# Attention scores and masks on 64 x 64 quarters of TensorE, rows ordered by sequence and token, value bias moved into the output bias

**Profile.** How to read it: one execution, slowest core, us unless ns; L and a number is a source line. 1 busy time by engine, 2 the same in 40 slices (tenths; PEclk the granted TensorE clock), 3 DMA queues, 4 the chain that set the end, 5 groups by cost and what they waited for, 6 DMA issues and landing times.

```text
span 2646.1 us, 52382 instructions
## 1 busy us (share of the span) xinstructions
PE 2317.3 (88%) x13804; PEld 1781.8 (67%) x13806; DVE 1848.2 (70%) x5236; ACT 926.9 (35%) x1734; POOL 1111.2 (42%) x1511
## 2 busy tenths in 40 slices
PE   4999999966999989999999889999985069999991
PEld 3777777755666669986666567777765057778881
DVE  5888888788788866658888767777766245554445
ACT  3333333311222234442222345444441034444440
POOL 2555555400777600017666033333320766753331
PEclk8999999977999999999999999999995589999995
DMA  7111111101655654546666600000000111211117
GB/s 188 54 50 49 49 49 49 32 1 44 172 172 169 171 148 160 160 133 167 164 168 170 180 16 14 14 15 13 15 7 0 49 55 57 61 54 45 44 45 197
DMA packets 249904, 225.08 MB, mean 85 GB/s; under 512 B 56058, under 2 KB 187076, under 8 KB 249796
## 3 DMA queue, kind: packets, MB, share of 16 engines
q1 hardware_dynamic: 228804, 180.66, 25.2%
q0 software_dynamic: 20992, 43.10, 5.4%
HBM read 144.85 MB, written 78.78 MB: 85 GB/s over the span
## 4 chain that ended last, share of the span: by engine, by line
PE 79%; DMA 7%; DVE 6%; issue 4%; POOL 2%; ACT 1%; SPq 1%; DVEq 0%; POOLq 0%; ACTq 0%
PE ps_a L880 9%; PE ps_s L826 8%; PE ps_c L1029 7%; PE ps_b L1192 5%; PE ps_t L840 4%; PE ps_d L848 3%; PE ps_b L868 3%; PE ps_a L1186 3%; PE ps_s L823 2%; DMA stage<-token_weights 2%; PE ps_c L854 2%; PE ps_s L1045 2%; PE ps_s L927 1%; PE ps_s L926 1%; PE ps_t L926 1%
## 5 line engine op out<-in xcount | busy, mean ns | idle before, releaser
L684 POOL DMA_INDIRECT xs_norm<-routed_results,wqk x192 | 190.6, 993 | 347.5 <-DMA routed_results<-xs_norm 264.1
L651 POOL TENSOR_TENSOR arena<-arena,half_mask 128x512 f32<-128x512 f32 x256 | 261.6, 1043 | 51.3 <-ACT arena L1254 38.1
L1029 PE MATMUL ps_c<-arena,down 128*128 128x512 f32 x528 | 270.9, 596 | 8.1 <-DVE arena L1847 8.0
L673 POOL DMA_INDIRECT routed_rows<-xs_norm,wqk x192 | 197.2, 1027 | 189.4 <-DVE wqk L1761 127.6
L826 PE MATMUL ps_s<-arena 128*128 128x512 f32 x512 | 264.5, 599 | 0.0
L880 PE MATMUL ps_a<-arena 128*128 128x34 f32 x2048 | 246.2, 276 | 10.7 <-ACT arena L1245 5.6
L880 PEld LDWEIGHTS ps_a<-arena 128*128 128x128 f32 x2048 | 240.3, 193 | 21.9 <-issue 17.9
L1310 ACT ACTIVATE arena<-ps_s 128x512 f32<-128x512 f32 x176 | 105.1, 597 | 299.9 <-PE ps_t L928 291.2
L631 POOL TENSOR_TENSOR x_res<-x_res,bias_o 128x128 f32 (+1 forms) x128 | 58.4, 456 | 327.7 <-DVE x_res L1530 327.3
L1512 DVE TENSOR_REDUCE arena<-ps_s 128x16 f32<-128x1024 f32 x128 | 156.8, 1225 | 53.5 <-PE ps_s L826 48.5
L1847 DVE TENSOR_TENSOR arena<-arena,stage 128x512 f32<-128x512 f32 x256 | 175.4, 685 | 22.9 <-DMA stage<-token_weights 22.8
(11 more groups left out here) (363 smaller groups left out, 5883.5 us busy)
## 6 DMA issues: line engine op xcount, KB each, us to landing
stage<-token_weights SPq DMA_DIRECT2D x512, 128.0 KB
routed_rows<-filler SPq DMA_DIRECT2D x64, 256.0 KB, 2.3
xs_norm<-routed_rows SPq DMA_DIRECT2D x64, 256.0 KB, 2.9
routed_results<-xs_norm SPq DMA_DIRECT2D x64, 256.0 KB, 2.0
expert_rows<-filler SPq DMA_DIRECT2D x8, 1161.0 KB
arena<-expert_rows SPq DMA_DIRECT2D x144, 64.5 KB
arena<-in_ctx_dram SPq DMA_DIRECT2D x128, 64.0 KB, 1.8
arena<-expert_results SPq DMA_DIRECT2D x16, 512.0 KB, 5.5
```

Of the source, the lines that this page charges most:

```text
L651: g.tensor_tensor(k_blocks[par][:, b], k_rot[par][:, S * b:S * b + S].unsqueeze(1).to_broadcast([P, HP, S]), half_mask[:].unsqueeze(2).to_ ...
L673: eng.indirect_dma_start(sent_dram, bass.IndirectOffsetOnAxis(ap=row_of[:, n, k:k + 1], axis=0), xs_norm[:, n, :], None).then_inc(m["sent" ...
L684: eng.indirect_dma_start(xs_norm[:, TOP0 * r + k, :], None, back_dram, bass.IndirectOffsetOnAxis(ap=row_of[:, n, k:k + 1], axis=0))\
L1029: t_.matmul(y_ps[:], down[:, c, :], hidden[c % HBUFS], start=(c == 0), stop=(c == C - 1))\
```

**Old kernel.**

| | before |
|---|---|
| time, median of 3 runs | 2652.95 us (2652.52 to 2659.55) |
| profiled execution: its own time / its span | 2647.88 us / 2646.1 us |
| busy: PE / PE weight load / DVE / ACT / POOL | 88% / 67% / 70% / 35% / 42% of the span |
| chain that ended last: PE / DMA / DVE | 79% / 7% / 6% |
| mean granted TensorE clock | 0.936 of full speed |
| stretch 200 to 400 us (attention, layer 0): PE / DVE / ACT / POOL busy | 198.63 / 179.34 / 74.52 / 105.44 us of 200 |
| stretch 1700 to 1900 us (attention, layer 1): PE / DVE / ACT / POOL busy | 195.88 / 147.07 / 98.34 / 72.43 us of 200 |

**Task.**

```python
def _L0_xattn_ref(query, key, value, padding_mask, is_causal, Wq, bq, Wk, bk, Wv, bv, Wo, bo):
    q, k, v = ...            # y = x @ W.T + bias, split in 16 heads of 8
    q = _apply_rotary(q, cos, sin)
    k = _apply_rotary(k, cos, sin)
    scores = jnp.einsum('bhqd,bhkd->bhqk', q, k) / math.sqrt(HEAD_DIM)
    scores = jnp.where(padding_mask[:, None, None, :] == 0, -1000000000.0, scores)
    if is_causal:
        causal = jnp.triu(jnp.ones((s, s), bool), k=1)
        scores = jnp.where(causal[None, None, :, :], -1000000000.0, scores)
    probs = jax.nn.softmax(scores, axis=-1)
    hidden = jnp.einsum('bhqk,bhkd->bhqd', probs, v)
    hidden = hidden.transpose(0, 2, 1, 3).reshape(b, s, HIDDEN)
    return hidden @ Wo.T + bo
...
x = x + jnp.tanh(g_xattn[0]) * _L0_xattn_ref(_layernorm(x, axis=-1), ctx_1024, ctx_1024, mask_BxS2_if1, 1, ...)
x = x + jnp.tanh(g_ffn[0]) * _L0_ffn_ref(...)      # mixture of 64 experts, 6 chosen
x = x + jnp.tanh(g_xattn[1]) * _L1_xattn_ref(...)  # no rotary, no biases but bo; mask given per query and key
x = x + jnp.tanh(g_ffn[1]) * _L1_ffn_ref(...)      # mixture of 8 experts, 2 chosen
```

**Patch.** The rows of the score tile become (sequence, token), its columns (head, key). A score product is now four f32 products of 64 rows by 64 columns by 512, one for each half of the heads and sequence, and the mask is written by four bf16 products of the same shape; they write the two partition halves and the two banks of `ps_s`. `q_halves` goes away: queries and keys stay together in `qk_rot`. The value projection becomes four products (64 tokens by 64 features), the output projection one product in place of four. The value bias is no longer added to the values: its product with the output weights is added to the output bias once. The arrays `masked` and `keep_in` hold the keys of both sequences on all 128 partitions, loaded by one broadcast in layer 0 and by two loads in layer 1. Copying the projected values goes from VectorE to ScalarE, the sum of the rotary terms from VectorE to GpSimd. The order of a TensorE step becomes query and key projections, scores, value projection, turn of the heads' output, turn of the inputs, turn of the probabilities, output projection, values product.

```diff
 HP = HEADS // 2
+V_COLS = 2 * 2 * HD + 2
...
-                    for b in range(2):
-                        eng.dma_start(keep_in[p.parity()][64 * b:64 * b + 64, :],
-                                      keep0_dram[bass.ds(p.times(2, plus=b), 1), :].squeeze(0)
-                                      .partition_broadcast(64)).then_inc(keep, 16)
+                    eng.dma_start(keep_in[p.parity()].rearrange("p b k -> p (b k)"),
+                                  keep0_dram[bass.ds(p.times(P), P)].partition_broadcast(P)).then_inc(keep, 16)
                 else:
-                    eng.dma_start(keep_in[p.parity()], keep1_dram[bass.ds(p.times(P), P), :])\
-                       .then_inc(keep, 16)
+                    for h in range(2):
+                        eng.dma_start(keep_in[p.parity()][S * h:S * h + S],
+                                      keep1_dram[bass.ds(p.times(P), P), :].rearrange("(b q) k -> q b k", b=2))\
+                           .then_inc(keep, 16)
...
             for i in range(2):
-                g.memset(q_halves[i], 0.0).then_inc(s["cleared"], 1)
                 g.memset(v_blocks[i], 0.0).then_inc(s["cleared"], 1)
-                g.memset(masked[i][:], 0.0).then_inc(s["cleared"], 1)
-            eng.wait_ge(s["cleared"], had["cleared"] + 6)
+            eng.wait_ge(s["cleared"], had["cleared"] + 2)
             for i in range(2):
-                for b in range(2):
-                    g.memset(v_blocks[i][64 * b:64 * b + 64, :, b, 2 * HD:2 * HD + 1], 1.0).then_inc(s["cleared"], 1)
-            eng.wait_ge(s["cleared"], had["cleared"] + 10)
+                for j in range(2):
+                    g.memset(v_blocks[i][S * j:S * j + S, :, 4 * HD + j:4 * HD + j + 1], 1.0).then_inc(s["cleared"], 1)
...
                     if L == 0:
+                        need(eng, s["rot_terms"], p.n(3), had["rot_terms"])
+                        need(eng, s["qk_rot"], p.n(2), had["qk_rot"])
+                        g.tensor_tensor(rot_sum, rot_terms[:, 0], rot_terms[:, 1], ALU.add).then_inc(s["rot_sum"], 1)
                         need(eng, s["rot_sum"], p.n(3), had["rot_sum"])
                         need(eng, s["qk"], p.n(1), had["qk"])
                         need(eng, s["k_blocks"], p.times(2, 2), had["k_blocks"])
-                        g.tensor_tensor(k_rot[par], rot_sum[:, 1, :], bias_rot[:, 1].rearrange("p b s -> p (b s)"),
-                                        ALU.add).then_inc(s["k_rot"], 1)
-                        need(eng, s["k_rot"], p.n(3), had["k_rot"])
-                        for half in range(2):
-                            rows = slice(S * half, S * half + S)
-                            g.tensor_tensor(q_halves[par][rows, :, half, :],
-                                            rot_sum[rows, 0, :].rearrange("p (b s) -> p b s", b=2),
-                                            bias_rot[rows, 0], ALU.add).then_inc(s["q_halves"], 1)
-                        need(eng, s["q_halves"], p.times(2, 3), had["q_halves"])
-                    need(eng, s["k_rot"], p.n(3), had["k_rot"])
+                        g.tensor_tensor(qk_rot[par], rot_sum, bias_rot[:].rearrange("p q b s -> p q (b s)"), ALU.add)\
+                         .then_inc(s["qk_rot"], 1)
+                    need(eng, s["qk_rot"], p.n(3), had["qk_rot"])
                     need(eng, s["qk"], p.n(1), had["qk"])
                     need(eng, s["x_new"], p.n(-1), had["x_new"])
                     for b in range(2):
                         g.tensor_tensor(k_blocks[par][:, b],
-                                        k_rot[par][:, S * b:S * b + S].unsqueeze(1).to_broadcast([P, HP, S]),
+                                        qk_rot[par][:, 1, S * b:S * b + S].unsqueeze(1).to_broadcast([P, HP, S]),
                                         half_mask[:].unsqueeze(2).to_broadcast([P, HP, S]), ALU.mult)\
                          .then_inc(s["k_blocks"], 1)
...
+            t.transpose(ps_b[:, 0:P], w_nat[:, 3, :], ident[:]).then_inc(s["w_turned"], 1)
             if L == 0:
-                eng.wait_ge(s["bias_turned"], had["bias_turned"] + 4)
+                t.transpose(ps_b[:, P:2 * P], bias_v[:], ident[:]).then_inc(s["w_turned"], 1)
+                eng.wait_ge(s["bias_turned"], 4)
                 for j in range(4):
                     mm = t.matmul(ps_c[:, j:j + 1], bias_perm[0:1, j // 2, j % 2, :], one[0:1, 0:1],
                                   start=True, stop=True)
                 mm.then_inc(s["w_turned"], 1)
+                eng.wait_ge(s["bias_v_kept"], 2)
+                t.matmul(ps_b[:, 2 * P:3 * P], bias_v[:], wo[:], start=True, stop=True).then_inc(s["w_turned"], 1)
...
+            def scores_of(par):
+
+                quarters = [(h, b) for h in range(2) for b in range(2)]
+
+                def dst(h, b):
+                    return ps_s[S * b:S * b + S, 512 * h:512 * h + 512]
+                for h, b in quarters:
+                    rows = slice(S * h, S * h + S)
+                    t.matmul(dst(h, b), spread[rows, 0, :], masked[par][rows, b, :].unsqueeze(1).to_broadcast([S, HP, S]),
+                             start=True, stop=True, skip_group_check=True)
+                for h, b in quarters:
+                    rows = slice(S * h, S * h + S)
+                    mm = t.matmul(dst(h, b), qk_rot[par][rows, 0, S * b:S * b + S],
+                                  k_blocks[par][rows, b].rearrange("p g k -> p (g k)"), start=False, stop=True,
+                                  skip_group_check=True)
+                mm.then_inc(s["qk"], 1)
 
             def step(p):
                 par = p.parity()
                 if p.has():
-                    need(eng, s["q_halves"], p.times(2, 1), had["q_halves"])
                     need(eng, s["k_blocks"], p.times(2, 1), had["k_blocks"])
-                    need(eng, s["masked"], p.times(2, 1), had["masked"])
+                    need(eng, s["masked"], p.n(1), had["masked"])
                     need(eng, s["shifted"], p.n(), had["shifted"])
+                if p.has(2):
+                    need(eng, s["xc_t"], p.n(3), had["xc_t"])
+                    freed = "rot_terms" if L == 0 else "qk_rot"
+                    need(eng, s[freed], p.n(2), had[freed])
+                    for j in range(4 if L == 0 else 2):
+                        mm = t.matmul(ps_b[:, P * j:P * j + P], wqk[:, j, :], xc_t[par][:, j % 2, :],
+                                      start=True, stop=True)
+                    mm.then_inc(s["projected"], 1)
+                if p.has():
+                    scores_of(par)
+                if p.has(1):
+                    need(eng, s["xc_t"], p.n(2), had["xc_t"])
+                    need(eng, s["v_blocks"], p.times(2, 1), had["v_blocks"])
+                    by_half = wv[:].rearrange("p (c j d) -> p c j d", j=2, d=HD)
                     for b in range(2):
-                        t.matmul(ps_s[:, 512 * b:512 * b + 512], spread[:].rearrange("p a s -> p (a s)"),
-                                 masked[par][:, b, :].unsqueeze(1).to_broadcast([P, HP, S]),
-                                 start=True, stop=True, skip_group_check=True)
-                        mm = t.matmul(ps_s[:, 512 * b:512 * b + 512], q_halves[par][:, b].rearrange("p h s -> p (h s)"),
-                                      k_blocks[par][:, b].rearrange("p g k -> p (g k)"), start=False, stop=True,
-                                      skip_group_check=True)
-                    mm.then_inc(s["qk"], 1)
+                        for j in range(2):
+                            mm = t.matmul(ps_c[S * j:S * j + S, S * b:S * b + S],
+                                          xc_t[p.parity(1)][:, 1, S * b:S * b + S], by_half[:, :, j, :],
+                                          start=True, stop=True)
+                    mm.then_inc(s["v_projected"], 1)
                 if p.has(-2):
                     need(eng, s["heads_out"], p.times(2, -1), had["heads_out"])
                     need(eng, s["x_mid"], p.n(-2), had["x_mid"])
-                    t.transpose(ps_d[:, 0:P], heads_out[par].rearrange("p b g d -> p (b g d)"), ident[:])\
-                     .then_inc(s["heads_turned"], 1)
-                if p.has(-1):
-                    need(eng, s["exp"], p.n(), had["exp"])
-                    need(eng, s["probs_t"], p.n(-1), had["probs_t"])
-                    q = p.parity(-1)
-                    for hp in range(HP):
-                        mm = t.transpose(ps_t[:, P * hp:P * hp + P],
-                                         scores[q][:, hp].rearrange("p b k -> p (b k)"), ident[:])
-                    mm.then_inc(s["p_turned"], 1)
-                if p.has(-2):
-                    need(eng, s["heads_t"], p.n(-1), had["heads_t"])
-                    for b in range(2):
-                        rows = slice(S * b, S * b + S)
-                        for h in range(2):
```

(193 more changed lines are left out.)

19 lines of the change are left out of this document (7 added, 12 removed).

**Predicted.** TensorE was taken to bound both attention stages. Gains of about 0.2 us a pair in layer 0 and 0.35 in layer 1, times 64 pairs each, gave 35 us, plus a little from shorter clearing: 2612 us, range 2555 to 2668.

**Effect.** The kernel now needs 0.74% more time.

| | before | changed |
|---|---|---|
| time, median of 12 runs each, same chip | 2654.26 us (2650.61 to 2661.14) | 2675.31 us (2659.74 to 2684.72) |
| ratio to before | | 1.0074, 95% interval 1.0054 to 1.0094: slower |
| profiled execution: its own time / its span | 2647.88 us / 2646.1 us | 2679.71 us / 2677.9 us |
| mean granted TensorE clock | 0.936 | 0.911 |
| first to last turn of the heads' output, over 63: a pair in layer 0 | 7.18 us (74.6 to 526.8) | 7.40 us (78.8 to 545.1) |

The two attention stages give (7.40 - 7.18 + 7.07 - 6.83) x 63 = 29 us of the 32 us between the profiled executions. From the page of the changed kernel: busy time of each engine, granted clock in 40 slices, and the chain that ended last.

The account below looks back on a forecast made before the run.

Parts of the forecast that it names:

- the score products on quarters would overlap: Attention scores and masks: partial overlap of the four quarters takes them from 2.16 to 1.25 us a pair, 0.9 gained.
- The fear that two passes on the same quarter would hold up the rest: Score products: both passes of an f32 product follow each other on one quarter, others queue, so some overlap is lost.
- the output projection would fall from 0.59 to 0.22 us: Output projection in each attention pair: from 0.59 to about 0.22 us, 0.37 us gained.
- the value projection in four products would cost 0.1 us more: Value projection in each attention pair: gives about 0.1 us of the gain back.
- the new order would leave TensorE idle for about 1.0 us a pair: Before the values product: only 0.22 us of output projection covers ScalarE's copy, some 1.25 us with hand-overs; about 1.0 idle.
- the sum: Per pair of layer 0: 0.9 + 0.37 - 0.1 - 1.0 = about 0.2 us gained.
- 0.2 us of gain a pair in layer 0 and 0.35 us in layer 1: Net gain a pair in the attention stages; layer 1 higher because some 0.15 us of present waits may go.
- a shorter clearing ahead of the stages: Before the attention stages: a little more gain, beyond the 35 us from the pairs.
- quarters that hardly overlap: Scores stay above 2 us, the new gap is unpaid, about 2690 us; strongest way to slower, which had 0.17 overall.
- full overlap: Four score quarters fully side by side: one mask and one product, 1.08 us a pair, and a time near 2570 us.

**Why the forecast of a gain was wrong.**

The main cause: the change shortened TensorE's work, but it also moved value projection, input turns and projections away from between the turn of the probabilities and the values product, where they had hidden ScalarE's copy of 1.01 us. TensorE now stands idle once in every pair, and these holes also lower its clock. With the old order put back, and the quarters and everything else kept, the kernel took 0.9548 of the time before; as changed it takes 1.0074. The order thus costs 5.3 points, about 139 us, against some 119 us that the rest earns. About 47 us of the 139 are lost clock. The new order alone, with scores on the full array, cost 122 us.

Point by point:

- That the score products on quarters would overlap and cost 1.25 us a pair instead of 2.16: right. The chain shows 0.34 + 0.86 = 1.20 us. Eight f32 records of 64 x 64 x 512 take 0.86 us, as long as the two full-width records of a single sequence did, so the four products run fully side by side. The fear that two passes on the same quarter would hold up the rest was unfounded. The Trainium skill, in "TensorE: Matmul & The Clock Gate", Part 3 on packing small matmuls, says that products at different positions of the array run at the same time; the trace agrees, with four of them in 0.86 us.
- That the output projection would fall from 0.59 to 0.22 us: right, 0.22 us with the old order put back. That the value projection in four products would cost 0.1 us more: right in sum. It takes 0.38 us itself against 0.42 before, but with the old order put back the turn behind it takes 0.26 us against 0.11, together 0.11 us more.
- That the new order would leave TensorE idle for about 1.0 us a pair behind the copy: right in kind and size. The hole is 0.88 us in layer 0 (23.7 us in 27 pairs) and 0.98 us in layer 1 (26.9 us in 441/16 pairs), 118.9 us in the whole profile. The values product behind it needs 1.97 instead of 1.71 us, and this restart of 0.26 us a pair stood at nothing in the sum. "TensorEngine Tiling (Array Packing)" of the Trainium skill, under PSUM Bottleneck, warns that after a faster TensorE the copy out of PSUM may become the limit. That is not what happened here: with the quarters in the old order TensorE never waited for this copy from 80 to 440 us of layer 0, and with the new order on the full array, where the scores are no faster, it waited 29.4 us for it from 80 to 570 us. The order uncovered the copy, at its old length of 1.01 us.
- That this leaves 0.2 us of gain a pair in layer 0 and 0.35 us in layer 1: right in sign and too high, as long as the clock is held. With seven idle turns put into each hole, which brought the clock back to 1.00, a pair took 7.08 us against 7.18 in layer 0 and 6.59 against 6.83 in layer 1, and the kernel 0.9896 of the time before, about 27 us faster; the forecast was 2612 us or 41 us faster. Some 6 of these 41 us were to come from a shorter clearing ahead of the stages. No run with the new order shows them: the first turn of the heads' output starts at 78.8 us (77.8 with the holes filled) against 74.6 before.
- The step that failed is one that the sum left out, the clock: it priced all work at the clock of before, 1.00 in both stages, and took a hole to cost its own length and no more. Holes of 0.88 to 0.98 us, one in each pair, went with a granted clock of 0.96 in layer 0 and 0.93 in layer 1, and at the lower level the score products took 1.71 us where they take 0.86. Filling the holes gave back 47 us, three quarters of the 62 us between the forecast (41 us faster) and the outcome (21 us slower), and more than the 27 us that the change earns with the clock held. So the sign of the result is decided by the clock; most of the loss against the old order is the uncovered copy.
- The forecast named one way to a slower kernel, quarters that hardly overlap (2690 us). The outcome of 2675 us came near it by luck: it was reached with full overlap, for which the forecast had said 2570. Neither figure follows from the forecast's own prices. With 1.08 in place of 1.25 us for the scores they give about 2590 us, and with 2 us about 2708.

A smaller effect was seen but not isolated. In layer 0 the load of the context now arrives late at times: in the changed kernel TensorE waited for it 4.1 us in ten pairs, and its landing took 2.5 us in the median against 1.8. With the holes filled the wait was 3.3 us in 12 pairs, and with the quarters in the old order 9.1 us in 20 pairs, so it does not explain why the changed kernel is the slowest of these. In that last kernel it may be part of what holds a pair of layer 0 at 6.30 us on average, where a pair without such a wait takes 6.05.

**What to carry to other kernels.**

When a change makes TensorE's work shorter and also moves its pieces, price the two apart: for each copy out of PSUM add up the work that lies between its producer and its consumer on TensorE, before and after, and keep that sum above the copy plus its hand-overs. A hole that comes back in each turn of the loop cost twice here, by its length and by the clock of the work around it; ask for both prices. A cheap test for the second is idle work put into the hole: if the time falls while the wait stays, it was the clock.

**What the runs showed of the hardware.**

With holes of 0.88 us in layer 0 and 0.98 us in layer 1 that come back every 7 us, the granted clock fell from 1.00 to 0.96 and 0.93 on average, by short stretches at the lower of its two levels (1.2 in place of 2.4 GHz; 0.50 from 1708 to 1712 us), although TensorE was still busy 375.29 of 430 us. Seven idle turns in each hole brought it back to 1.00. With the new order and scores on the full array the holes were 0.50 and 0.60 us and the clock 0.91 and 0.95; what else decides how far it falls no run shows. "TensorE: Matmul & The Clock Gate", Part 1 of the Trainium skill, has the clock follow how busy the engine has lately been; by that rule the filled holes should give the clock back, and the trace agrees. The changed kernel's runs also scatter more, 2659.74 to 2684.72 us against 2650.61 to 2661.14, and the fastest of them had the highest mean clock (0.921 against 0.913 in the slowest).

A change from full-width to quarter products shows a price in the chain: the four masks take 0.34 us at full clock where one bf16 product of the same length takes 0.22 on the full array. "TensorEngine Tiling (Array Packing)", Key Properties, of the Trainium skill says that switching the mode drains TensorE. The trace fits that with 0.12 us, but no run isolates it from the issue of four products in place of one. Other changes of shape show a like price: a turn takes 0.26 us behind the half-width value projection and 0.11 behind another turn, and the value projection of before took 0.42 us behind the half-width output projection and 0.22 behind full-width scores (new order, full array).

At full clock, behind a wait for the copy, the sixteen records of the values product take 1.97 us, with the hole filled or not, and 1.71 where they follow without a wait.
